# Edge steps reordered to two in flight, source rows turned per gather, and the seam rows stored in rows of their own instead of by scatter

## The edit

The edge loop is reordered on VectorE, TensorE and ScalarE. A round now does, for step s, the maximum, and for step s-1 the quotient and the last scan, then the one-hot columns of a later step, and then both sums of step s; so two steps are in flight. TensorE turns the attributes of the next step as one accumulation over the bank, then does the mask and count matmuls, and then adds the source rows tile by tile, each tile behind a semaphore of its own. The rows of the seam are no longer written over: they go by one plain store into two rows behind the zero row (`MID_ROW`), and the pair that holds them is given that row number in `pair_row` by a few operations more in the preparation. SyncE issues the first eight loads of `x` ahead of the stores of the last two edge steps. `find_pair_rows` stands behind the merge.

```diff
@@ constants
-    NO_ROW = ZERO_ROW + 2
+    MID_ROW = ZERO_ROW + 2
-    MERGED = 10
+    MERGED = 14
...
-        gathered = [sem(f"gathered{i}") for i in range(RE)]
+        gathered = [[sem(f"gathered{i}_{k}") for k in range(G)] for i in range(RE)]
@@ SyncE
-                s = slot.step(-7)
-                if s:
+                s = slot.step(-6)
+                if s and not (s.known and s.j >= NI - 2):
...
             sp.wait_ge(turned, NI)
+            for j in range(R):
+                sp.dma_start(x_in[:, j, :, :], node_rows(x, j)).then_inc(x_here[j], 16)
+            for j in (NI - 2, NI - 1):
+                sp.wait_ge(rows_made, j + 1)
+                for half in range(2):
+                    sp.dma_start(edge_pairs(seg_rows, half, j), row_out[:, j % 2, :, half]).then_inc(rows_stored[j % RE], 16)
+            sp.wait_ge(m_dve, MERGED)
+            sp.dma_start(seg_rows[MID_ROW:MID_ROW + 2, :], mid_rows[:, :]).then_inc(mid_stored, 16)
@@ GpSimd
-                        ).then_inc(gathered[slot], 16)
+                        ).then_inc(gathered[slot][k], 16)
...
             pool.wait_ge(zero_stored, 16)
-            pool.wait_ge(m_dve, MERGED)
-            for a in range(2):
-                nc.gpsimd.indirect_dma_start(
-                    out=seg_rows.rearrange("r (c a) -> (r c) a", a=1),
-                    out_offset=bass.IndirectOffsetOnAxis(ap=cut_at[0:C, a:a + 1], axis=0),
-                    in_=mrg[0:C, 15 + a:16 + a], in_offset=None,
-                ).then_inc(merged_stored, 16)
-            pool.wait_ge(merged_stored, 32)
+            pool.wait_ge(mid_stored, 16)
             pool.wait_ge(p_dve, PAIRS_FOUND)
@@ VectorE, find_pair_rows and edges
-                v.tensor_scalar(pair_row[:, :, :], upto[:, :, :], float(ZERO_ROW), None, ALU.add).then_inc(p_dve, 1)
+                v.tensor_tensor(pair_row[:, :, :], upto[:, :, :], pair_base[:, :, :], ALU.add).then_inc(p_dve, 1)
...
-                r = slot.step(-1)
-                if r:
-                    dve.wait_ge(e_made, r.j + 1)
...
-                    v.tensor_tensor_scan(state[:, 1, now(r.slot)], c_ps[:, r.slot % 2, :], e_exp[:, r.slot % 2, :],
...
-                    v.tensor_tensor_scan(state[:, 2, now(r.slot)], c_ps[:, r.slot % 2, :], e_msg[:, r.slot % 2, :],
...
-                q = slot.step(-2)
+                q = slot.step(-1)
                 if q:
+                    dve.wait_ge(a_made, q.j + 1)
                     dve.wait_ge(inv_made, q.j + 1)
...
+                if s and s.known and s.j == NI - 2:
+
+                    count_up_to()
+                if s:
+                    dve.wait_ge(e_made, s.j + 1)
+
+                    v.scalar_tensor_tensor(e_msg[:, s.slot % 2, :], msg_ps[:, s.slot % 2, :], 0.0, e_exp[:, s.slot % 2, :],
+                                           ALU.max, ALU.mult).then_inc(weighed, 1)
+                    dve.wait_ge(c_made, s.j + 1)
...
+                    v.tensor_tensor_scan(state[:, 1, now(s.slot)], c_ps[:, s.slot % 2, :], e_exp[:, s.slot % 2, :],
...
+                    v.tensor_tensor_scan(state[:, 2, now(s.slot)], c_ps[:, s.slot % 2, :], e_msg[:, s.slot % 2, :],
...
+                if s and s.known and s.j == NI - 2:
+
+                    find_block_starts()
-            pipeline(dve, edges, NI, RE, 3, 2, back=2 + RE)
+            pipeline(dve, edges, NI, RE, 3, 1, back=1 + RE)
...
+            dve.wait_ge(m_pe, 2)
+            v.tensor_copy(mid_rows[:, :], mid_ps).then_inc(m_dve, 1)
+
+            find_pair_rows()
@@ TensorE, edges
-                    pe.wait_ge(gathered[s.slot], 128 * s.turn + 128)
-                    for k in range(G):
-                        t.matmul(msg_ps[:, s.slot % 2, k * P:(k + 1) * P], attr[:, s.slot, k].rearrange("p h c -> p (h c)"),
-                                 ident[:, :], start=True, stop=False)
-                        ins = t.matmul(msg_ps[:, s.slot % 2, k * P:(k + 1) * P], x_src[:, s.slot, k].rearrange("p h c -> p (h c)"),
-                                       ident[:, :], start=False, stop=True)
-                    ins.then_inc(turned, 1)
                 if q:
                     pe.wait_ge(held, q.j + 1)
                     for k in range(G):
                         ins = t.transpose(back_ps[:, 0, k * P:(k + 1) * P], hold[:, q.slot % 2, k * P:(k + 1) * P], ident[:, :])
                     ins.then_inc(turned_back, 1)
+                n = slot.step(1)
+                if n:
+                    wait(pe, weighed, n.j - 1)
+                    pe.wait_ge(attr_here[n.slot], 32 * n.turn + (48 if n.known and n.j == NI - 1 else 32))
+                    for k in range(G):
+                        t.matmul(msg_ps[:, n.slot % 2, k * P:(k + 1) * P], attr[:, n.slot, k].rearrange("p h c -> p (h c)"),
+                                 ident[:, :], start=(k == 0), stop=False, skip_group_check=True)
...
+                if n:
+                    for k in range(G):
+                        pe.wait_ge(gathered[n.slot][k], 32 * n.turn + 32)
+                        ins = t.matmul(msg_ps[:, n.slot % 2, k * P:(k + 1) * P], x_src[:, n.slot, k].rearrange("p h c -> p (h c)"),
+                                       ident[:, :], start=False, stop=(k == G - 1), skip_group_check=True)
+                    ins.then_inc(turned, 1)
```

More of the change, by code:

```diff
@@ L157, in gnn_resnorm @@
         mid_cnt = sb("mid_cnt", [P, 11])
-        mid_int = sb("mid_int", [P, 3], I32)
-        cut_at = sb("cut_at", [P, 2], I32)
+        mid_int = sb("mid_int", [P, 7], I32)
+        pair_ids = sb("pair_ids", [P, NB, PAIRS])
+        pair_mid = sb("pair_mid", [P, NB, PAIRS])
+        pair_base = sb("pair_base", [P, NB, PAIRS])
+        mid_pair = sb("mid_pair", [P, 1])
+        mid_rows = sb("mid_rows", [2, C])
+        both_halves = sb("both_halves", [P, C])
         w1_in = sb("w1_in", [P, 2, C])
@@ L617, in _ @@
             then(v.tensor_scalar(mid_int[:, 0:1], small_ps[:, 0:1], -1.0, None, ALU.add))
[L618 to L619 removed]
+            then(v.tensor_scalar(mid_int[:, 1:2], mid_int[:, 0:1], GROUP - 1, None, ALU.bitwise_and), last=False)
+            then(v.tensor_scalar(mid_int[:, 2:3], mid_int[:, 0:1], GROUP.bit_length() - 1, None, ALU.arith_shift_right),
+                 last=False)
@@ L622, in _ @@
             then(v.tensor_copy(mid_cnt[:, 5:7], small_ps[:, 1:3]))
[L623 to L633, removed]
+            then(v.tensor_scalar(mid_int[:, 3:4], mid_cnt[:, 6:7], float(-1 - HALF), 0.0, ALU.add, ALU.max))
@@ new lines, in _ @@
+            then(v.tensor_scalar(mid_int[:, 5:6], mid_int[:, 3:4], GROUP.bit_length() - 1, None, ALU.arith_shift_right),
+                 last=False)
+            v.tensor_scalar(mid_int[:, 4:5], mid_int[:, 3:4], GROUP - 1, None, ALU.bitwise_and).then_inc(column_made, 1)
+            then(v.tensor_tensor(mid_cnt[:, 7:8], mid_cnt[:, 6:7], mid_cnt[:, 5:6], ALU.is_gt), last=False)
+            then(v.tensor_tensor(mid_cnt[:, 9:10], mid_cnt[:, 4:5], mid_f[:, 0:1], ALU.is_equal), last=False)
+            then(v.tensor_scalar(mid_int[:, 6:7], mid_i[:, 0:1], 1, None, ALU.arith_shift_right))
@@ new lines, in _ @@
+            then(v.tensor_scalar(mid_cnt[:, 10:11], mid_cnt[:, 9:10], -1.0, 1.0, ALU.mult, ALU.add), last=False)
+            then(v.tensor_copy(mid_pair[:, :], mid_int[:, 6:7]))
+            then(v.tensor_scalar(pair_mid[:, :, :], pair_ids[:, :, :], mid_pair[:, 0:1], None, ALU.is_equal))
+            then(v.tensor_scalar(pair_base[:, :, :], pair_mid[:, :, :], float(MID_ROW - ZERO_ROW), float(ZERO_ROW),
+                                 ALU.mult, ALU.add), last=False)
+            then(v.memset(mrg[:, :], 0.0), last=False)
@@ L635, in _ @@
+            then(v.tensor_tensor(both_halves[:, :], ident[:, 0:C], ident[:, C:P], ALU.add))
             dve.wait_ge(w_turned, 1)
@@ L668, in count_up_to @@
                 v.tensor_copy(odd_has[:, :, :], code_part[:, 1]).then_inc(p_dve, 1)
-                v.tensor_scalar(some[:, :, :], code_part[:, 0], 0.0, None, ALU.is_gt).then_inc(p_dve, 1)
+                v.scalar_tensor_tensor(some[:, :, :], code_part[:, 0], 0.0, pair_mid[:, :, :], ALU.is_gt, ALU.is_gt).then_inc(p_dve, 1)
                 dve.wait_ge(p_dve, 6)
@@ L713, in edges @@
                                          ALU.mult, ALU.max).then_inc(maxed, 1)
-                r = slot.step(-1)
-                if r:
-                    dve.wait_ge(e_made, r.j + 1)
[L718 to L725, removed]
-                    v.tensor_tensor_scan(state[:, 1, now(r.slot)], c_ps[:, r.slot % 2, :], e_exp[:, r.slot % 2, :],
-                                         0.0 if first else state[:, 1, end_of(r.slot)],
-                                         ALU.mult, ALU.add).then_inc(d_made, 1)
-                if s and s.slot == RE - 1 and not (s.known and s.j == NI - 1):
                     dve.wait_ge(maxed, s.j + 1)
-                    v.tensor_copy(state[:, 0, 0:1], state[:, 0, RE * GROUP:]).then_inc(carried, 1)
-                if s:
```

(112 more changed lines are left out.)

72 lines of the change are left out of this document (45 added, 27 removed).

## The program it belongs to

```python
src, dst = edge_index
msg = relu(x[src] + edge_attr) + 1e-07
m = segment_max(msg, dst, num_segments=N); m = where(isfinite(m), m, 0.0)
e = exp(msg - m[dst])
alpha = e / segment_sum(e, dst, num_segments=N)[dst]
out = segment_sum(alpha * msg, dst, num_segments=N) + x
h = relu(_layer_norm(out @ W1.T + b1, g1, be1))
y = h @ W2.T + b2
return _layernorm(x + y)
```

## The kernel as it stood

| | |
|---|---|
| time, median of 3 runs (lowest to highest) | 853.52 us (853.05 to 853.79) |
| the profiled execution's own time | 854.2 us |
| its span in the trace | 852.4 us |
| busy, share of the span | DVE 83%, PE 79%, ACT 75%, POOL 67%, PEld 50% |
| mean granted TensorE clock | 0.888 |
| the chain that ended last, shares | PE 38%, POOL 35%, issue 14%, DVE 6%, DMA 5% |
| the two largest lines in that chain | POOL gathers of L500 33%, PE L972 11% |

### Profiler output for the unedited kernel

How to read it: one execution, slowest core, us unless ns; L and a number is a source line. 1 busy time by engine, 2 the same in 40 slices (tenths; PEclk the granted TensorE clock), 3 DMA queues, 4 the chain that set the end, 5 groups by cost and what they waited for, 6 DMA issues and landing times.

```text
span 852.4 us, 13576 instructions
## 1 busy us (share of the span) xinstructions
PE 671.7 (79%) x3357; PEld 426.0 (50%) x3357; DVE 707.7 (83%) x1254; ACT 643.4 (75%) x1178; POOL 569.7 (67%) x602
## 2 busy tenths in 40 slices
PE   1487876887787788888777873189999999999993
PEld 1354554655555455555545541045555556555652
DVE  4789999989889988889998875038889888988885
ACT  0488779777777877777787732069999999999993
POOL 7777777777777777777777720477777767777400
PEclk9999999888888888888888885589999999999996
DMA  5334445444444444444444323224555555454411
GB/s 104 63 68 122 101 112 126 100 103 109 101 117 108 101 100 101 100 106 111 118 103 98 77 59 109 88 66 129 150 152 139 141 142 145 140 135 136 117 49 47
DMA packets 143080, 91.45 MB, mean 107 GB/s; under 512 B 69728, under 2 KB 121138, under 8 KB 143046
## 3 DMA queue, kind: packets, MB, share of 16 engines
q1 hardware_dynamic: 117798, 64.53, 26.3%
q0 software_dynamic: 18880, 25.73, 15.3%
q10 hardware_dynamic: 6374, 0.90, 0.6%
HBM read 52.31 MB, written 38.79 MB: 107 GB/s over the span
## 4 chain that ended last, share of the span: by engine, by line
PE 38%; POOL 35%; issue 14%; DVE 6%; DMA 5%; ACT 1%; SPq 1%; DVEq 0%; POOLq 0%; ACTq 0%
POOL rows_in L500 33%; PE psum L972 11%; PE psum L980 10%; PE psum L988 6%; PE psum L962 3%; PE psum L920 3%; DMA rows_in<-in_x_dram,src_idx 3%; PE psum L922 3%; PE psum L968 2%; POOL quot L523 2%; DMA seg_rows<-mrg,cut_at 1%; DMA raw<-in_src_dram 1%; DVE state L743 1%; DVE hold L774 0%; DMA seg_rows<-row_out 0%
## 5 line engine op out<-in xcount | busy, mean ns | idle before, releaser
L500 POOL DMA_INDIRECT rows_in<-in_x_dram,src_idx x368 | 348.0, 946 | 112.2 <-issue 108.2
L523 POOL DMA_INDIRECT quot<-seg_rows,pair_row x196 | 192.8, 984 | 75.3 <-issue 66.4
L1050 ACT ACTIVATE row_out<-psum,eps_col 128x1024 f32<-128x1024 f32 x49 | 54.6, 1114 | 113.4 <-PE psum L928 113.3
L1069 ACT ACTIVATE off_p<-node_ids,minus_p 128x128 bf16<-128x128 bf16 x392 | 119.1, 386 | 25.8 <-DVE mid_int L618 25.8
L920 PE MATMUL psum<-ident,rows_in 128*128 128x128 f32 x392 | 106.2, 365 | 17.2 <-DMA rows_in<-in_x_dram,src_idx 17.0
L922 PE MATMUL psum<-ident,rows_in 128*128 128x128 f32 x392 | 102.9, 357 | 0.0
L972 PE MATMUL psum<-w_t,same_bc 128*128 128x64 f32 x784 | 98.7, 280 | 0.0
L980 PE MATMUL psum<-state,mean_w 128*128 128x512 f32 x196 | 96.7, 616 | 2.0 <-ACT state L1085 2.0
L972 PEld LDWEIGHTS psum<-w_t,same_bc 128*128 128x128 f32 x784 | 92.0, 193 | 11.1 <-issue 10.9
L920 PEld LDWEIGHTS psum<-ident,rows_in 128*128 128x128 f32 x392 | 84.0, 265 | 25.7 <-issue 16.0
L711 DVE TENSOR_TENSOR_SCAN state<-same_bc,state,psum 128x512 f32<-128x512 f32 x49 | 62.6, 1278 | 40.9 <-PE psum L922 40.9
(11 more groups left out here) (173 smaller groups left out, 1318.7 us busy)
## 6 DMA issues: line engine op xcount, KB each, us to landing
seg_rows<-row_out SPq DMA_DIRECT2D x98, 256.0 KB, 2.7
rows_in<-in_x_dram SPq DMA_DIRECT2D x48, 256.0 KB, 2.9
out_dram<-row_out SPq DMA_DIRECT2D x48, 256.0 KB, 2.1
rows_in<-in_edge_attr_dram SPq DMA_DIRECT2D x91, 128.0 KB
rows_in<-in_x_dram,src_idx POOLq DMA_INDIRECT x368
quot<-seg_rows,pair_row POOLq DMA_INDIRECT x196, 2.8
rows_in<-in_edge_attr_dram ACTq DMA_DIRECT2D x6, 128.0 KB
rows_in<-in_x_dram,src_slot POOLq DMA_INDIRECT x24
```

The lines of the kernel that those rows point to most:

```text
L500: nc.gpsimd.indirect_dma_start(out=x_src[:, slot, k, half, :], out_offset=None, in_=x, in_offset=bass.IndirectOffsetOnAxis(ap=which, axis= ...
L523: nc.gpsimd.indirect_dma_start(out=agg[:, j % 4, 2 * q:2 * q + 2, :].rearrange("p k c -> p (k c)"), out_offset=None, in_=seg_rows[0:NO_ROW ...
L1069: ins = a.activation(off_p[:, 2 * k + half, :], node_ids[:, :], ACT.Abs, bias=minus_p[:, bass.ds(h.j * G + k, 1), half])
```

## On the chip

Faster: a run takes 2.6% less time than it did.

The changed kernel takes 831.24 us (median; 829.48 to 831.90) against 853.65 us: the ratio is 0.9735, with a 95% interval of 0.9718 to 0.9752, or 22.4 us less. The profiled execution took 831.9 us, its span is 829.7 us.

The account below looks back on a forecast made before the run. GpSimd's gathers were taken to pace the edge stage, so only the seam before the node stage could shrink: -10 - 10.4 - 3 + 1.5 = -22 us, giving 831.5 us, between 823 and 845.

Parts of the forecast that it names:

- The edge stage keeps its length: Edge stage: GpSimd's gathers stay and pace steps of 9.95 us, from 36.6 to 495.5 us, so its length should stay.
- The drain loses one round, 10 us: Last step's first scan to end of last row_out: 23.4 us falls to about 13.5 us, saving 10 us.
- The scatters cost 10.4 us between row_out and the first node gather: Last row_out to first node gather: 14.9 us falls to about 4.5 us with a plain store, saving 10.4 us.
- The last step starts 3 us sooner: Last gather's issue to last scan's start, 7.9 us: tile-by-tile turning saves perhaps 4 us, less block starts; 3 us given.
- 1.5 us are taken back by preparation and lag: Longer preparation and some lag in the steps were to add back 1.5 us.
- The way to the slower side: Edge rounds become a cycle averaging 10.5 us at TensorE's lower clock: 46 rounds cost 25 us, ending near 857 us.

## Review

### Why the prediction was right

The kernel became 22.4 us shorter, 831.24 against 853.65 us, because the stretch between the last gather of source rows and the first gather of the node stage shrank from 47.1 to 23.2 us (495.5 to 542.6, now 495.9 to 519.0). GpSimd starts no gather there, and the node stage can't start without one. Two causes carry this: the edge steps have one round less to drain and their last step starts sooner (12.7 us, measured with the scatters and the order of the loads put back, in a kernel that keeps the new merge and its plain store), and the two scatters are gone (8.6 us more when they are taken out of that kernel). Together that is 21.4 us, against 22.4 us for the whole change. How the 12.7 us divide between the drain and the earlier start is read from the traces; no run undid the drain alone.

**The edge stage keeps its length, because GpSimd's gathers pace it.** Right. The 368 gathers ran from 36.6 to 495.5 us before and from 36.8 to 495.9 us after; that is 10.0 us a step of eight, where the prediction took 9.95 us. With 0.57 us more work for VectorE in each round, about 26 us in all, the last gather still started at 496.0 us, and the kernel took 834.17 us.

**The drain loses one round, 10 us.** It lost 9.5: from the last step's first scan to the end of its last row_out the trace has 23.4 us before and 13.9 us after. Before, the sums of the last step waited for a further round and its last scan for another: the sums began 9.4 us after the first scan, in the row below, and the last scan 19.8 us after it (524.07). Now the sums come in the same round, and only the last scan waits for one: they begin 6.0 us (506.85) and 10.3 us (511.18) after the first scan (500.86).

```profile
513.72 1.27 DVE L726 TENSOR_TENSOR_SCAN state<-psum,state,work 128x512 f32<-128x512 f32 x1
```

**The scatters cost 10.4 us between row_out and the first node gather.** The size was right: 14.9 us became 4.3 us, 10.7 us less. What the wait consists of was not foreseen. The prediction took the 9 us of waiting for the scatter as one thing. With the scatters put back and the loads of x kept early, GpSimd waited 6.1 us, with the DMA engines idle; with the loads behind the last stores, so that 2 MB moved at the same time, it waited 8.7 us. So some 6 us of the wait are the two scatters' own and 2.6 us come from sharing the DMA engines. The 9.0 us of wait and the 2.1 us in which the two scatters were issued make 11.1 us; the plain store gives back 0.4 us of them. Without scatters the order of the loads makes no difference that can be told: 832.79 against 831.24 us, with intervals that overlap, and 4.3 us from row_out to the first node gather in both traces.

The Trainium skill, on the page "DMA: Bandwidth & Descriptors", section "Anatomy of one DMA — SWDGE (gpsimd) path", gives about 2 us of fixed cost for a DMA issued by GpSimd, most of it the receipt of the write. The gathers' median of 2.5 us to landing comes near it; the two scatters of 64 single values, 4.3 and 6.1 us with idle DMA engines, do not.

**The last step starts 3 us sooner.** It was 3.8 us: from the end of the last gather's issue to the last first-scan passed 7.9 us before and 4.0 us after. With attributes and source rows turned together again behind one wait, this scan began 2.0 to 2.5 us later, so the larger part of the 3.8 us comes from turning rows as they land. The prediction had no term for the rest. In the kernel before, TensorE began to turn the last rows at 500.6 us only, because two small matmuls of the block starts stood in front and waited for VectorE, as the row below shows; in the new order, with the rows turned together, it began at 499.1 us.

```profile
500.15 0.45 PE L913 MATMUL psum<-upto,before_w 128*128 128x49 f32 x2 [2.10 <-DVE upto L673]
```

In the changed kernel TensorE is no longer what this scan waits for: the rows are turned at 499.95 us, and the scan starts at 500.86, right behind VectorE's block starts.

**1.5 us are taken back by preparation and lag.** 1.3 us were, but only 0.4 us of it is preparation and lag, by which the last gather starts later; that the sum came out was partly luck. The other 0.9 us stand at the very end: the node gathers take 257.8 us in both kernels, and from the last of them to the end pass 52.0 us before and 52.9 us after. The weight loads of the last block, before and then after, show it: the same 16 took 2.61 and 3.49 us, and TensorE's granted clock while they ran was 0.66 before and 0.50 after.

```profile
837.70 2.61 PEld L972 LDWEIGHTS psum<-w_t,same_bc 128*128 128x128 f32 x16 [0.23 <-ACT same_bc L1100]
```

```profile
814.27 3.49 PEld L1000 LDWEIGHTS psum<-w_t,same_bc 128*128 128x128 f32 x16 [0.44 <-ACT same_bc L1131]
```

**The way to the slower side, a round that becomes a cycle longer than the gathers' pace.** It did not come. Where VectorE ran without waiting for the gathers, from 48.9 to 278.7 us, a round took 9.2 us; VectorE's work in it was the 8.9 us that the prediction took. Behind that it kept the gathers' 10.0 us and waited 18.9 us in 21 rounds. With 0.57 us more work a round it took 9.7 us, still under the gathers' pace. The prediction put this case at a low TensorE clock. The granted clock rose instead, from 0.84 to 0.94 in the same 120 us, and where it was low after the change, as in the 40 us below (granted clock 0.83, third number from the end), first scans still came 10.0 us apart (408.9 to 449.0 us, four rounds).

```profile
405.00:445.00 40.00, 33.79 (x157) 19.13 (x156) 35.85 (x67) 30.94 (x69) 30.25 (x33) 0.83 0.45 105
```

### What to carry to other kernels

Where one engine paces a pipelined stage, a reorder of the others can't shorten the stage, but it shortens what comes behind the pacing engine's last instruction: count the rounds between that instruction and the first one of the next stage, and price each piece of that stretch from its timeline. A scatter of a few values on that stretch costs its whole landing (6.1 us here for two), so look for rows of their own that a plain store can write. Before adding work to an engine that is close behind the pacer, find a stretch in which it waits for nothing and compare its round there with the pacer's (9.2 against 10.0 us here). A wait summed over the whole stage says too little, because there is none while the engine catches up: 19.1 us of waiting stood here beside room for 26 us of work.

### What the runs showed of the hardware that was not expected

- Two scatters of 64 values of 4 bytes each landed 4.3 and 6.1 us after their issue, with the DMA engines at a share of 0.01 or less, where gathers of 128 rows landed in 2.5 us (median); 2 MB of loads at the same time made the 6.1 us 8.7 us.
- TensorE's granted clock in the window from 165 to 285 us rose from 0.84 to 0.94 of full speed (more of the time at 2.4 GHz, less at 1.2 GHz) with its busy time at 96.5 us before and 94.4 us after, though 13 rounds began in it instead of 12. With the attributes and source rows turned together again it was 0.94 and 0.97 in two traces, so doing the attribute matmuls apart is not what raised it; the cause is open. The stage got no shorter by it, since GpSimd paces it.
